# Attention block on one core: the next group's projections take places among this group's score strips, and the closing layer is cut into parts

## The chip, the cores and the metric

The kernel runs on one core of one Trainium2 chip. TensorE multiplies matrices into PSUM, VectorE, ScalarE and GpSimd do the elementwise work, and SyncE issues the transfers. The metric is the device time of one execution in microseconds (us). The profile calls the engines PE (PEld for its weight loads), DVE, ACT, POOL and SP.

## The reference

A block of a transformer on x of 1024 rows and 512 columns, in float32:

```
mod = silu(c) @ wmod                      # six rows of 512: sa, ca, ga, sb, cb, gb
h = layernorm(x) * (1 + ca) + sa
q, k, v = h @ dequant(qw_q, qw_k, qw_v)   # 4-bit codes, one scale per 128 rows; 32 query heads, 8 key heads of 128
q, k = rope(q), rope(k)
a = softmax(causal(q k^T / sqrt(128)))    # 4 query heads share one key head
x = x + ga' * ((a v) @ dequant(qw_o))
h = layernorm(x) * (1 + cb) + sb
y = h @ W_base^T + b + sum over the 2 best of 8 experts of p_e * 2 * B_e (A_e h)
out = x + gb' * y                         # the primed gates have |gate| >= 0.25
```

## The kernel before

**Groups.** The work is cut into 8 groups (`NKV`), one key head with its 4 query heads each. A group has 48 projection parts (`project`: 6 outputs, numbered j, keys 0, queries 1 to 4, values 5; two halves of 512 rows; 4 parts of the inner dimension, 2 matmuls each), then 48 score strips (`scores`, 3 matmuls each, since every operand is a rounded high part and a low rest), and for each of the 36 pairs of a query tile and a key tile a transposition of probabilities (`turn`), the parts `high` (ACT) and `low` (DVE, L1454), and `values` (3 matmuls, L1581 to L1583). After each second query tile come 8 `out` tasks (8 for a pair of tiles, 4 matmuls each, L1739 and L1740), which are added into `acc` by DVE (`add`, L1427) or by ACT and POOL (`sum`, L1000). Query tiles go in the order 7, 0, 6, 1, 5, 2, 4, 3 (`ORDER`).

**What a projection costs the other engines.** A part lands in PSUM. ACT scales the first of four into `proj_ring` (`first_part`), DVE adds the other three (`combine`, L1383). Then comes the rotation: DVE multiplies by the sine (`rotate`, L1397), ACT swaps the halves (`swap`), POOL multiplies by the cosine and adds (`rot_sum`, L962 and L966), ACT rounds (`rot_high`) and POOL takes the rest (`rot_low`, L955). `proj_ring` has 3 places; output j waits for `rot_low` of j - 3.

**The ring.** Projections and strips share 3 banks of PSUM (`ring`). Each waits until the user three places earlier has been read: by `max` on DVE (L1447), by `first_part` or by `combine`. In the list of places (`ITEMS`) all 48 projections of a group stand ahead of its 48 strips, so the projections of group n + 1 begin when the last strip of group n is out.

**Codes.** SP loads weight codes in 8 pieces a group into the two places of `w_int`: first the 4 output pieces of group n, then the 4 of the projections of group n + 1. POOL turns each into numbers (`codes_o` L986, `codes` L979), and a place is loaded again when it has.

**Order.** Every task has an engine, a cost in us and a list of what it waits for. `list_schedule` plays the program through with these, and writes out one fixed order for each engine; on the chip each engine takes its list in that order and waits by semaphores. On PE it holds two kinds in proportion, filling (`project`, `scores`) and others (`turn`, `turn_v`, `values`, `out`); `LEAD`, `PREFERENCE` and tables of favours shift its choices.

**The closing.** After group 7, the sums are turned and added to x (`acc_turn` L1750, `mix_add` L1434), normalised again, turned (`turn_h` L1594, two banks), scaled on ACT (`affine` L1068) and split into `h_high` and `h_low` (L955). For each half of 4 tiles (c = 0, 1) the router runs: `router` (12 matmuls), `logits_turn`, the choice of the two best on DVE (`top_in` and `top`, L1525 to L1551: 23 small instructions linked by waits, with an exponential on ACT between), `mix_turn` (L1817), `spread` (L1823), and `lora_mix`. `dense` (12 matmuls a tile), `lora` and `experts` follow, `bias` comes from POOL (L948), and `final` (L1571) on DVE adds a tile's result, which SP stores. `dense`, `lora` and `experts` use banks that are free after the last `acc_turn`.

## Time and profile before

| what | value |
|---|---|
| median of 3 runs | 1013.2 us (1012.6 to 1015.57) |
| the profiled execution, own time | 1010.18 us |
| its span, first to last instruction | 1008.4 us |
| PE busy | 958.2 us, 95% of the span |
| PE weight loads busy | 798.2 us, 79% |
| DVE busy | 900.8 us, 89% |
| ACT busy | 737.6 us, 73% |
| POOL busy | 766.0 us, 76% |
| mean granted clock of PE | 0.990 |

A matmul's record runs from its start to the end of its way through the array, so records of matmuls that follow each other overlap, and PE can be called busy without a gap while matmuls come late. The distance from start to start says how fast they come.

### The profile page before, as it was taken

The numbers are of one execution on the slowest core, as the hardware profiler recorded it, in microseconds if no ns is written. First come the engines' busy times: TensorE is split into PE (matmuls) and PEld (weight loads), VectorE is DVE, ScalarE is ACT, GpSimd is POOL, SyncE is SP. The second block draws the span as 40 slices with busy tenths as digits, with TensorE's granted clock in tenths as the row PEclk, the third lists the DMA queues.
The fourth block names the chain that finished last, engine by engine and source line by source line (L and its number), as shares of the span: only waits on it lengthen the run. The fifth ranks groups of instructions, "written<-read, shape, count | busy, mean of one in ns | idle before, by whom it ended". The sixth has DMA issues, their size and how long they took to land.

```text
span 1008.4 us, 17493 instructions
## 1 busy us (share of the span) xinstructions
PE 958.2 (95%) x5380; PEld 798.2 (79%) x5380; DVE 900.8 (89%) x2139; ACT 737.6 (73%) x1532; POOL 766.0 (76%) x739
## 2 busy tenths in 40 slices
PE   5899999999999999999999999999999999998698
PEld 3678877898778877888789877887789877886476
DVE  7989899989998999889998999889998999887653
ACT  3577887878777887788777887787877787778321
POOL 5776598759995799669985899579985999668630
PEclk9999999999999999999999999999999999999789
DMA  9422000020002100110002000110002001102001
GB/s 324 143 85 64 22 1 1 22 67 19 1 8 62 39 1 2 37 59 12 1 12 73 23 1 1 54 53 1 1 22 64 1 2 63 53 22 72 5 32 53
DMA packets 20877, 39.73 MB, mean 39 GB/s; under 512 B 3240, under 2 KB 6704, under 8 KB 20784
## 3 DMA queue, kind: packets, MB, share of 16 engines
q1 hardware_dynamic: 20784, 38.60, 12.2%
q8 instruction: 44, 0.72, 0.3%
q14 instruction: 49, 0.40, 0.1%
HBM read 36.50 MB, written 2.10 MB: 38 GB/s over the span
## 4 chain that ended last, share of the span: by engine, by line
PE 42%; POOL 34%; DVE 12%; issue 7%; ACT 4%; DMA 0%; POOLq 0%; SPq 0%; DVEq 0%; ACTq 0%
POOL acc L1000 10%; PE bank L1716 7%; POOL proj_f L966 6%; POOL proj_f L962 6%; POOL q_lo L955 5%; PE bank L1581 5%; PE bank L1583 4%; PE bank L1582 4%; PE ring L1700 4%; PE ring L1702 4%; PE ring L1701 4%; POOL prob L1007 3%; DVE prob L1447 2%; PE ring L1677 2%; PE bank L1739 2%
## 5 line engine op out<-in xcount | busy, mean ns | idle before, releaser
L1007 POOL TENSOR_SCALAR prob<-prob,inv_sum 128x1024 f32<-128x1024 f32 (+7 forms) x256 | 191.9, 757 | 141.5 <-DVE inv_sum L1408 138.4
L1159 ACT ACTIVATE prob<-prob,neg_max 128x1024 f32<-128x1024 f32 (+7 forms) x256 | 197.5, 774 | 52.3 <-DVE neg_max L1447 52.1
L1454 DVE TENSOR_TENSOR pt_lo<-bank,pt_hi 128x512 fp32r<-128x512 f32 x288 | 196.7, 683 | 16.2 <-ACT pt_hi L1056 14.7
L1056 ACT ACTIVATE pt_hi<-bank 128x512 fp32r<-128x512 f32 x288 | 170.9, 597 | 50.0 <-PE bank L1716 45.3
L1716 PE MATMUL bank<-ident,prob 128*128 128x128 f32 x1152 | 172.0, 274 | 5.7 <-POOL prob L1007 2.2
L1716 PEld LDWEIGHTS bank<-ident,prob 128*128 128x128 f32 x1152 | 137.8, 140 | 43.2 <-DVE pt_lo L1454 10.0
L1447 DVE CUSTOM_DVE_ANT_0 prob<-ring,mask 128x512 f32<-128x512 f32 (+5 forms) x256 | 133.7, 533 | 15.1 <-PE ring L1702 13.0
L1677 PE MATMUL ring<-h_hi,w_hi 128*128 128x512 f32 x336 | 140.5, 418 | 7.0 <-DVE w_f L1383 4.1
L1700 PE MATMUL ring<-k_hi,q_hi 128*128 128x512 f32 (+5 forms) x384 | 142.2, 370 | 1.5 <-DVE neg_max L1447 1.0
L1739 PE MATMUL bank<-ctx_hi,wo_codes 128*128 128x256 f32 x512 | 136.1, 294 | 5.2 <-DVE ctx_lo L1459 2.4
L1677 PE MATMUL ring<-h_lo,w_hi 128*128 128x512 f32 x336 | 132.3, 394 | 0.0
L1702 PE MATMUL ring<-k_hi,q_lo 128*128 128x512 f32 (+5 forms) x384 | 131.1, 341 | 0.0
L1701 PE MATMUL ring<-k_lo,q_hi 128*128 128x512 f32 (+5 forms) x384 | 130.8, 341 | 0.0
L1740 PE MATMUL bank<-ctx_lo,wo_codes 128*128 128x256 f32 x512 | 130.3, 284 | 0.0
L1383 DVE SCALAR_TENSOR_TENSOR proj_f<-ring,scales,proj_f 128x512 f32<-128x512 f32 x168 | 124.4, 740 | 5.3 <-PE ring L1677 4.4
L1581 PE MATMUL bank<-pt_hi,v_hi 128*128 128x512 f32 x288 | 121.2, 421 | 3.9 <-DVE pt_lo L1454 2.5
L1427 DVE SCALAR_TENSOR_TENSOR acc<-bank,scale_o,acc 128x256 f32<-128x256 f32 x256 | 110.8, 474 | 9.2 <-PE bank L1740 8.4
L1739 PEld LDWEIGHTS bank<-ctx_hi,wo_codes 128*128 128x128 f32 x512 | 98.5, 192 | 21.2 <-issue 11.1
L1583 PE MATMUL bank<-pt_hi,v_lo 128*128 128x512 f32 x288 | 114.0, 396 | 0.0
L1582 PE MATMUL bank<-pt_lo,v_hi 128*128 128x512 f32 x288 | 113.7, 395 | 0.0
L1740 PEld LDWEIGHTS bank<-ctx_lo,wo_codes 128*128 128x128 f32 x512 | 98.8, 193 | 4.5
L1000 POOL TENSOR_TENSOR acc<-acc,w_f 128x512 f32<-128x512 f32 x62 | 91.5, 1477 | 2.8 <-ACT w_f L1192 2.7
(181 smaller groups left out, 2173.1 us busy)
## 6 DMA issues: line engine op xcount, KB each, us to landing
w_int<-in_qkv_w SPq DMA_DIRECT2D x28, 384.0 KB, 3.0
w_int<-in_o_w SPq DMA_DIRECT2D x32, 256.0 KB, 2.6
acc<-in_mod_t SPq DMA_DIRECT2D x12, 512.0 KB, 7.0
prob<-in_hid SPq DMA_DIRECT2D x4, 512.0 KB, 5.4
out_x<-acc SPq DMA_DIRECT2D x8, 256.0 KB, 2.0
prob<-in_first_s SPq DMA_DIRECT2D x5, 256.0 KB, 8.5
cos_s<-in_hid SPq DMA_DIRECT2D x4, 256.0 KB, 2.7
sin_s<-in_hid SPq DMA_DIRECT2D x4, 256.0 KB, 3.5
```

The source lines that it names most:

```text
L1000: pool.tensor_tensor(share, share, part, ALU.add).then_inc(acc_c, 1)
L1007: ins = pool.tensor_scalar(probs(t, g), probs(t, g), inv_sum[:, u:u + 1], 1.0, ALU.mult, ALU.mult)
L1159: ins = act.activation(probs(t, h + i), probs(t, h + i), ACT.Exp, bias=neg_max[:, u:u + 1], scale=-1.0, accum_out=row_sum[:, u:u + 1])
L1454: dve.tensor_tensor(pt_lo[:, u, :], pt_ps[u][:, :], f32(pt_hi[:, u, :]), ALU.subtract).then_inc(pt_lo_done, 1)
L1581: pe.matmul(dst, left[0], right[0], start=start, stop=False)
L1677: mm = pe.matmul(project_at(j, u), w_hi[:, kt, j * HD:(j + 1) * HD], h[:, kt, c * CH:(c + 1) * CH], start=h is h_hi, stop=h is h_lo)
L1700: pe.matmul(dst, qh, k_hi[:, a:b], start=True, stop=False)
L1701: pe.matmul(dst, qh, k_lo[:, a:b], start=False, stop=False)
L1702: pe.matmul(dst, ql, k_hi[:, a:b], start=False, stop=True).then_inc(slot_filled, 1)
L1716: mm = pe.transpose(pt_ps[u][:, h * P:(h + 1) * P], probs(t, h, kb * P, (kb + 1) * P), ident[:, :])
L1739: pe.matmul(dst, codes, ctx_hi[:, p % 2, h, :], start=True, stop=False)
L1740: mm = pe.matmul(dst, codes, ctx_lo[:, p % 2, h, :], start=False, stop=True)
```

## The change

- One list of ring places for the whole program. Of group n + 1, the 24 parts of the keys and the first two queries (`AHEAD` = 3) stand among the strips of group n, two after three strips, from the 13th strip on (`ALONE` = 12); the other 24 stand behind the last strip, as before.
- The rounded keys and queries of group n + 1 go where those of group n lie, so `rot_high` of the outputs 0, 1 and 2 waits for the last strip of group n that reads them (`last_use`): for the keys, the last strip of all.
- Codes of the projections of group n + 1 are loaded and turned ahead of the output codes of group n.
- In the closing, `router`, `lora` and `dense` are planned in 4 parts each; the `dense` of the first three tiles (`SOON`) goes into a bank of the ring and is added by DVE on its own (`early`), ahead of `experts`, which then start a sum of their own; the `lora` of the first half goes into the router's bank.
- The choice of the two best needs 19 linked instructions instead of 23; its scratch is in PSUM for the most part, and the exponential runs beside the second search.
- `turn_h` has one bank in place of two; the second layer norm's `variance` moves from POOL to DVE; the planner's constants and tables are new.

The diff, cut to its core (`...` marks what is left out: the tables of favours, names that follow from the new list, dispatch):

```diff
-ITEMS = [("project", j, KT * c + kt) for j in range(PROJ) for c in range(2) for kt in range(KT)] + [("scores", t, u) for t, u in HEADS]
 RING = 3
-assert len(ITEMS) % RING == 0
-
-
-FIRST_ITEMS = [("project", j, KT * c + KT - 1) for j in range(PROJ) for c in range(2)] + ITEMS[2 * KT * PROJ:]
-assert len(FIRST_ITEMS) % RING == 0
-
-
-def user_before(item):
-
-    i = ITEMS.index(item)
-    return (*ITEMS[i - RING], 0 if i >= RING else 1)
+AHEAD, ALONE = 3, 12
+
+
+def ring_items():
+
+    items = [(0, "project", j, KT * c) for j in range(PROJ) for c in range(2)]
+    for n in range(NKV):
+        strips = [(n, "scores", t, u) for t, u in HEADS]
+        parts = [(n + 1, "project", j, u) for j in range(PROJ) for u in range(2 * KT)] if n < NKV - 1 else []
+        among = parts[:2 * KT * AHEAD]
+        for i, item in enumerate(strips):
+            items.append(item)
+            k = (len(strips) - ALONE, i + 1 - ALONE)
+            while among and len(among) * k[0] > 2 * KT * AHEAD * (k[0] - k[1]):
+                items.append(among.pop(0))
+        items += parts[2 * KT * AHEAD:]
+    return items
+
+
+ITEMS = ring_items()
+PLACE = {item: i for i, item in enumerate(ITEMS)}
+
+
+def ring_place(n, kind, a, b):
+
+    return PLACE[n, kind, a, b // KT * KT if (n, kind) == (0, "project") else b]
+
+
+def last_use(j):
+
+    return [(t, u) for t, u in HEADS if t == ORDER[-1] and j in (0, strip(t, u)[0] + 1)][-1]
...
 DENSE = ORDER
+SOON = 3
...
-        work.add("act", 0.54, "rot_high", j, c, [("rot_sum", j, c, 0)])
+        work.add("act", 0.54, "rot_high", j, c, [("rot_sum", j, c, 0), ("scores", *last_use(j), 1)])
...
-        work.add("pool", 0.15, "variance", t, n, [("aggregate", t, n, 0)])
-        work.add("pool", 0.47, "deviation", t, n, [("variance", t, n, 0)])
+        work.add(*(("dve", 0.12) if n else ("pool", 0.15)), "variance", t, n, [("aggregate", t, n, 0)])
+        work.add("pool", 0.5, "deviation", t, n, [("variance", t, n, 0)])
...
-        bank = ("affine", ORDER[i - DEPTH], 1, 0) if i >= DEPTH else ("max", *HEADS[-1], 0)
+        bank = ("affine", ORDER[i - 1], 1, 0) if i else ("max", *HEADS[-1], 0)
...
+    for i, (n, kind, a, b) in enumerate(ITEMS):
+        if n and i >= RING:
+            work[n, kind, a, b][2].append(reader(*ITEMS[i - RING]))
...
-        free = [("spread_copy", HALVES[i - 1], 0, 0)] if i else [("max", *HEADS[-1], 0)]
-        table.add("pe", 2.6, "router", c, 0, h + free + [("low_ffn", KT - 1, 0, 0)])
-        table.add("act", 0.7, "logits_copy", c, 0, [("router", c, 0, 0)])
+        free = [("lora_mix", HALVES[i - 1], 0, 0)] if i else [("max", *HEADS[-1], 0)]
+        for kt in range(KT):
+            table.add("pe", 0.66, "router", c, kt, h + free + [("low_ffn", KT - 1, 0, 0)])
+        table.add("act", 0.7, "logits_copy", c, 0, [("router", c, KT - 1, 0)])
         table.add("pe", 0.3, "logits_turn", c, 0, [("logits_copy", c, 0, 0)])
-        table.add("dve", 0.4, "top_in", c, 0, [("logits_turn", c, 0, 0)] + [("mix_turn", HALVES[0], 0, 0)] * i)
+        table.add("dve", 1.8, "top_in", c, 0, [("logits_turn", c, 0, 0)])
         table.add("act", 0.3, "top_exp", c, 0, [("top_in", c, 0, 0)])
-        table.add("dve", 4.2, "top", c, 0, [("top_exp", c, 0, 0)])
+        table.add("dve", 2.3, "top", c, 0, [("top_exp", c, 0, 0)] + [("mix_turn", HALVES[0], 0, 0)] * i)
         table.add("pe", 0.45, "mix_turn", c, 0, [("top", c, 0, 0)])
         table.add("act", 0.7, "mix_copy", c, 0, [("mix_turn", c, 0, 0)])
         table.add("pe", 0.9, "spread", c, 0, [("mix_copy", c, 0, 0)])
         table.add("act", 0.6, "spread_copy", c, 0, [("spread", c, 0, 0)])
-        table.add("pe", 2.6, "lora", c, 0, [("router", c, 0, 0), ("lora_mix", HALVES[0], 0, 0) if i else ("acc_turn", ORDER[-1], 0, 0)])
-        table.add("dve", 0.62, "lora_mix", c, 0, [("lora", c, 0, 0), ("spread_copy", c, 0, 0)])
+        for kt in range(KT):
+            table.add("pe", 0.66, "lora", c, kt, [("router", c, KT - 1, 0), ("acc_turn", ORDER[-1], 0, 0) if i else ("spread_copy", c, 0, 0)])
...
+        if i < SOON:
+            free = ("early", DENSE[i - 1], 0, 0) if i else ("max", *HEADS[-1], 0)
+        elif i < SOON + 4:
+            free = ("mix_add", ORDER[-4 + i - SOON], 0, 0)
+        else:
+            free = ("final", DENSE[SOON - 1], 0, 0)
+        for kt in range(KT):
+            table.add("pe", 0.66, "dense", t, kt, [("h_low", t, 1, 0), ("low_ffn", KT - 1, 0, 0), free] + [("acc_turn", ORDER[-1], 0, 0)] * (SOON <= i < SOON + 2))
+        room = [("dense", t, KT - 1, 0)]
+        if i < SOON:
+            table.add("dve", 0.6, "early", t, 0, [("dense", t, KT - 1, 0), ("bias", t, 0, 0)])
+            room = [("final", DENSE[i - 1], 0, 0) if i else ("early", DENSE[SOON - 1], 0, 0)]
+        table.add("pe", 0.65, "experts", t, 0, room + [("lora_low", POS[t] // 4, 0, 0), ("b_low", 0, 0, 0)])
         table.add("dve", 0.6, "final", t, 0, [("experts", t, 0, 0), ("bias", t, 0, 0)])
...
-NEAR, LATE, SETTLE = 0.45, 0.085, 27.4
-PREFERENCE, LEAD = 22.6, 5.8
...
+NEAR, LATE, SETTLE = 0.45, 0.085, 37.2
+PREFERENCE, LEAD = 5.7, 1
...
+        r_prob, *r_hot = (prob_64[:, 1216 + 32 * i:1248 + 32 * i].rearrange("p (t e) -> p t e", e=E) for i in range(3))
+        r_tmp, r_rest, r_second, r_share = (ring[:, 2, 32 * i:32 * i + 32].rearrange("p (t e) -> p t e", e=E) for i in range(2, 6))
+        r_ps = [ring[:, 2, 256 + REP * i:256 + REP * (i + 1)] for i in range(3)]
...
+        dense_ps = [ring[:, 1, :]] * SOON + [out_ps[0][:, :], ctx_ps[:, :], pt_ps[0][:, :], pt_ps[1][:, :], ring[:, 1, :]]
+        router_ps, lora_bank = ring[:, 2, :], [ring[:, 2, :], out_ps[1][:, :]]
...
             for lap in range(NKV - 1):
-                out_pieces(lap)
-                qkv_pieces(lap + 1)
+                qkv_pieces(lap + 1, (0, 1))
                 if lap + 2 < NKV:
                     sp.wait_ge(*((combined, input_part(lap, PROJ - 1, 2 * KT - 1)) if lap else (first_done, first_of(0, PROJ - 1, 1))))
                     load_scales(lap + 2)
+                qkv_pieces(lap + 1, (2, 3))
+                out_pieces(lap)
...
             def rope_high(n, j, c):
                 act.wait_ge(rot_sum, rope(n, 2 * j + c))
+                if n:
+                    act.wait_ge(slot_filled, slot_item(n - 1, "scores", *last_use(j)))
                 cols = slice(c * CH, (c + 1) * CH)
                 copy(tile_of(j)[0][:, cols], proj_ring[j % 3][:, cols], rot_hi)
...
+            def first_of_largest(dst, values, largest):
+
+                routed(dve.tensor_tensor(r_tmp, values, all_experts(largest), ALU.is_equal))
+                routed(dve.tensor_tensor(r_tmp, r_tmp, ranks, ALU.mult))
+                routed(dve.tensor_reduce(r_col[1], r_tmp, AX.X, ALU.max))
+                routed(dve.tensor_tensor(dst, r_tmp, all_experts(r_col[1]), ALU.is_equal))
 
             def top_in(c):
 
                 dve.wait_ge(logits_ps, half(c))
                 logits = router_ps[:, 0:REP * E].rearrange("p (t e) -> p t e", e=E)
                 routed(dve.tensor_reduce(r_col[0], logits, AX.X, ALU.max))
-                dve.tensor_tensor(r_exp, logits, all_experts(r_col[0]), ALU.subtract).then_inc(router_in, 1)
+                first_of_largest(r_hot[0], logits, r_col[0])
+                routed(dve.scalar_tensor_tensor(r_rest, r_hot[0], -1e30, logits, ALU.mult, ALU.add))
+                routed(dve.tensor_reduce(r_ps[0], r_rest, AX.X, ALU.max))
+                dve.tensor_tensor(r_col[2], r_ps[0], r_col[0], ALU.subtract).then_inc(router_in, 1)
 
             def top_two(c):
 
+                dve.wait_ge(router_in, half(c))
+                routed(dve.tensor_reduce(r_col[0], r_rest, AX.X, ALU.max))
+                first_of_largest(r_second, r_rest, r_col[0])
                 dve.wait_ge(router_exp, half(c))
-                routed(dve.tensor_reduce(r_col[0], r_exp, AX.X, ALU.add))
-                routed(dve.reciprocal(r_col[1], r_col[0]))
+                routed(dve.tensor_scalar(r_ps[1], r_col[2], 1.0, None, ALU.add))
+                routed(dve.reciprocal(r_ps[2], r_ps[1]))
+                routed(dve.tensor_tensor(r_col[3], r_col[2], r_ps[2], ALU.mult))
+                routed(dve.tensor_tensor(r_share, r_hot[0], all_experts(r_ps[2]), ALU.mult))
+                routed(dve.tensor_tensor(r_hot[1], r_second, all_experts(r_col[3]), ALU.mult))
                 if half(c) == 2:
                     dve.wait_ge(mix_t_ps, 1)
-                routed(dve.tensor_tensor(r_prob, r_exp, all_experts(r_col[1]), ALU.mult))
-                ranks = rank[:, 0:REP * E].rearrange("p (t e) -> p t e", e=E)
-                for i in range(2):
-                    src, top = (r_prob, r_exp)[i], r_col[2 + i]
-                    routed(dve.tensor_reduce(top, src, AX.X, ALU.max))
-                    routed(dve.tensor_tensor(r_tmp, src, all_experts(top), ALU.is_equal))
-                    routed(dve.tensor_tensor(r_tmp, r_tmp, ranks, ALU.mult))
-                    routed(dve.tensor_reduce(r_col[0], r_tmp, AX.X, ALU.max))
-                    routed(dve.tensor_tensor(r_hot[i], r_tmp, all_experts(r_col[0]), ALU.is_equal))
-                    if i == 0:
-                        routed(dve.scalar_tensor_tensor(r_exp, r_hot[0], -2.0, r_prob, ALU.mult, ALU.add))
-                routed(dve.tensor_tensor(r_col[0], r_col[2], r_col[3], ALU.add))
-                routed(dve.reciprocal(r_col[1], r_col[0]))
-                for i in range(2):
-                    routed(dve.tensor_tensor(r_col[2 + i], r_col[2 + i], r_col[1], ALU.mult))
-                    routed(dve.tensor_tensor(r_hot[i], r_hot[i], all_experts(r_col[2 + i]), ALU.mult))
-                dve.tensor_tensor(r_prob, r_hot[0], r_hot[1], ALU.add).then_inc(mix_done, 1)
+                dve.tensor_tensor(r_prob, r_share, r_hot[1], ALU.add).then_inc(mix_done, 1)
```

## Rows read from the trace of the kernel before

**Rows 1.** The page's first part: busy time of each engine over the span.

```profile
PE 958.2 (95%) x5380; PEld 798.2 (79%) x5380; DVE 900.8 (89%) x2139; ACT 737.6 (73%) x1532; POOL 766.0 (76%) x739
```

**Rows 2.** Busy time by stretch: stretch, length, then busy us and instructions by engine.

```profile
338.40:362.00 23.60, 23.60 (x143) 20.19 (x141) 22.82 (x40) 20.53 (x43) 21.81 (x19) 1.00 0.05 17
362.00:397.00 35.00, 33.24 (x168) 24.40 (x168) 34.75 (x54) 27.63 (x51) 33.60 (x26) 1.00 0.00 1
397.00:449.70 52.70, 52.43 (x322) 46.94 (x321) 47.08 (x155) 40.33 (x95) 36.26 (x44) 1.00 0.15 45
...
449.70:560.90 111.20, 109.23 (x630) 91.51 (x629) 104.56 (x247) 88.41 (x185) 91.60 (x87) 1.00 0.08 24
```

**Rows 3.** Timeline of PE: first projection matmul of two groups (start, us, what).

```profile
338.53 0.40 PE L1677 MATMUL ring<-h_hi,w_hi 128*128 128x512 f32 x1
...
449.80 0.40 PE L1677 MATMUL ring<-h_hi,w_hi 128*128 128x512 f32 x1
```

**Rows 4.** Timeline of PE, 386.08 to 388.37 us.

```profile
386.08 0.28 PE L1739 MATMUL bank<-ctx_hi,wo_codes 128*128 128x256 f32 x1
...
386.77 0.39 PE L1677 MATMUL ring<-h_hi,w_hi 128*128 128x512 f32 x1
...
387.70 0.60 PE L1716 MATMUL bank<-ident,prob 128*128 128x128 f32 x4
...
388.37 0.40 PE L1582 MATMUL bank<-pt_lo,v_hi 128*128 128x512 f32 x1
```

**Rows 5.** Groups of DVE's instructions, 449.7 to 560.9 us (busy, mean ns).

```profile
L1383 DVE SCALAR_TENSOR_TENSOR proj_f<-ring,scales,proj_f 128x512 f32<-128x512 f32 x24 | 17.7, 739 | 0.9 <-PE ring L1677 0.8
...
L1397 DVE TENSOR_TENSOR prob<-proj_f,sin_s 128x512 f32<-128x512 f32 x8 | 10.2, 1281 | 0.0
```

**Rows 6.** Groups of POOL's instructions in the same stretch.

```profile
L962 POOL TENSOR_TENSOR proj_f<-proj_f,cos_s 128x512 f32<-128x512 f32 x8 | 10.4, 1294 | 0.4 <-ACT rot_b L1056 0.4
```

**Rows 7.** Timeline of PE in the closing, with its idle time ahead in brackets.

```profile
944.01 0.40 PE L1583 MATMUL bank<-pt_hi,v_lo 128*128 128x512 f32 x1
951.96 1.02 PE L1817 MATMUL ring<-ident,prob 128*8 128x128 f32 x4 [7.55 <-DVE prob L1551]
...
953.20 0.41 PE L1739 MATMUL bank<-ctx_hi,wo_codes 128*128 128x256 f32 x1
953.41 0.41 PE L1740 MATMUL bank<-ctx_lo,wo_codes 128*128 128x256 f32 x1
...
965.07 1.07 PE L1750 MATMUL bank<-ident,acc 128*128 128x128 f32 x8 [1.02 <-DVE acc L1427]
...
1004.80 0.39 PE L1583 MATMUL bank<-k_hi,q_lo 128*128 128x512 f32 x1
```

**Rows 8.** Timeline of DVE and ACT in the closing.

```profile
941.99 0.18 DVE L1525 TENSOR_REDUCE small<-ring 128x4 f32<-128x32 f32 x1
...
944.75 0.58 ACT L1056 ACTIVATE ctx_hi<-bank 128x512 fp32r<-128x512 f32 x1
...
945.68 1.18 DVE L1541 TENSOR_TENSOR prob<-prob 128x32 f32<-128x32 f32 x1
...
951.82 0.68 DVE L1459 TENSOR_TENSOR ctx_lo<-bank,ctx_hi 128x512 fp32r<-128x512 f32 x1
...
953.87 1.73 DVE L1427 SCALAR_TENSOR_TENSOR acc<-bank,scale_o,acc 128x256 f32<-128x256 f32 x4 [0.91 <-PE bank L1740]
...
972.14 3.03 ACT L1068 ACTIVATE w_int<-ring,mod_col 128x128 f32<-128x128 f32 x8 [1.79 <-PE ring L1594]
...
988.02 0.19 DVE L1541 TENSOR_TENSOR prob<-prob 128x32 f32<-128x32 f32 x1
```

**Rows 9.** Busy time by stretch in the closing (after the engines: clock, DMA).

```profile
936.30:1008.40 72.10, 59.47 (x264) 46.11 (x264) 36.59 (x92) 16.02 (x35) 21.80 (x23) 0.88 0.08 30
944.40:965.10 20.70, 11.72 (x44) 8.83 (x44) 14.86 (x37) 4.14 (x9) 7.41 (x6) 0.59 0.00 0
```

**Rows 10.** Busy time by stretch, the opening up to the first strip.

```profile
0.00:64.60 64.60, 50.57 (x192) 37.98 (x193) 55.87 (x112) 33.82 (x53) 44.64 (x49) 0.97 0.61 207
```

More of the change, by code:

```diff
@@ L281, in program_tasks @@
         del work[0, "codes", kt, 0]
[L282 to L283 removed]
+    for i, (n, kind, j, u) in enumerate(ITEMS):
+        if n:
+            continue
+        room = [reader(*ITEMS[i - RING])] if i >= RING else []
         if kind == "scores":
[L285 to L286 removed]
+            work[0, "scores", j, u][2].extend(room)
             continue
@@ L397 @@
-TILE_FAVOUR = {"out/1": -1, "out/2": 24.5, "out/3": -0.8, "project/0": 10.7, "project/1": 1.1, "project/3": -0.4,
[5 rows of a table removed]
+NEAR, LATE, SETTLE = 0.45, 0.085, 37.2
+PREFERENCE, LEAD = 5.7, 1
+FAVOUR = {"add": -8.2, "codes": 19.3, "codes_o": 17.8, "combine": 0.5, "ctx_low": 12.4, "first_part": 6.2, "high_o":
+          3.8, "low": 2.5, "low_o": 4.2, "out": 2.1, "output": -5.3, "project": -1.4, "rot_high": -6.9, "rot_low":
+          1.1, "rotate": -18, "scale_o": 1.4, "scores": -0.7, "turn": 1.6}
+FIRST_FAVOUR = {"add": 0.1, "aggregate": 19.2, "columns": -1.1, "constants": 10.6, "ctx_high": 19.2, "ctx_low": 12.5,
+                "deviation": -22, "exp": 3.4, "first_part": 17.6, "gate_sign": 14.4, "high": 3.5, "high_o": 7.5,
+                "low": 15.6, "norm": 28.5, "normed": 13.3, "out": -2.2, "output": 8.8, "project": 7.6, "rot_high": -3,
+                "rot_low": -2.7, "rot_sum": 8.4, "scale_o": -8.2, "scales": 24.1, "silu": 4.9, "silu_exp": 0.4,
+                "silu_rows": -0.6, "sum": 7, "swap": -0.3, "turn": 2.3, "turn_rest": -1.3, "turn_x": 1.2, "v_high":
+                -0.3, "v_low": 1.7, "values": -8.3, "variance": 1.5, "w_high": 25.9, "w_scaled": 0.8, "x_full": 21.3,
+                "x_high": 33.9, "x_low_a": 1.9}
@@ new lines @@
+LAST_FAVOUR = {"acc_turn": 19.8, "add": -0.6, "affine": -8, "aggregate": 7, "b_high": -5.7, "b_low": 7.1, "bias": 6.1,
+               "codes": -13.5, "codes_o": -13.5, "combine": -9.5, "ctx_high": 5.6, "dense": -31, "deviation": -7.7,
+               "experts": -2, "first_part": -5.9, "gate_ffn": -3.7, "gate_lora": -0.3, "gate_rows": -15, "h_high":
+               -5.1, "h_low": -10, "high": 6.9, "high_o": -7.1, "inverse": -1.2, "logits_copy": 0.6, "lora": 3.6,
+               "lora_low": -3.2, "lora_mix": 12.9, "low": 12.8, "low_o": -10.9, "max": 6.6, "mix_add": -35.9,
+               "mix_copy": 2.8, "mix_gate": -16.3, "norm": -7.2, "out": 17.8, "output": 3.4, "project": 1.6,
+               "rot_low": -0.4, "router": -5, "scale_o": -2.6, "scales": -5.8, "scores": -10.6, "spread_copy": -9.6,
+               "sum": 19.3, "turn": 12.9, "turn_h": 12.8, "turn_v": -12.8, "v_high": -3.8, "values": -2.3}
@@ L1514, in work @@
                     final(a)
+                elif kind == "early":
+                    early(a)
+                elif kind == "variance":
+                    variance(a)
             wide = [P, REP, E]
```

265 lines of the change are left out of this document (123 added, 142 removed), and 14 rows, old and new, of the table TILE_FAVOUR.

## The prediction

> **What bounds the kernel now.** I read the page's busy shares first, then busy time by stretch, then timelines where a stretch stood out. The shares say that PE is nearly always busy (95%), with DVE close behind (89%) [rows 1]; but PE's records overlap, so 95% does not say that its matmuls come as fast as they can.
>
> By stretch, one group from the middle falls in two kinds [rows 2]. From 362 to 397 us, the second half of the projections, DVE is busy 34.75 of 35.00 us and PE's weight loads only 24.40 (70%). From 397 to 450 us, strips without projections, the weight loads fill 46.94 of 52.70 us (89%) and DVE 47.08 (89%). So the bound changes: DVE while projections run, PE while strips run, and each has slack while the other sets the pace. From 338 to 362 us both are dense at once: DVE 22.82 of 23.60 us (97%), PE without a gap.
>
> The next step is what PE would need if matmuls came without waits. A group repeats every 449.80 - 338.53 = 111.27 us [rows 3]. Six narrow matmuls of `out` take 386.77 - 386.08 = 0.69 us, 0.115 each; four of 512 columns take 387.70 - 386.77 = 0.93, 0.2325 each; a transposition of four tiles with what it delays behind it takes 388.37 - 387.70 - 0.2325 = 0.44 [rows 4]. A group has 96 projection matmuls (22.3 us), 108 of `values` (25.1), strips with as many columns as 108 such (25.1), 128 of `out` (14.7) and 38 transpositions (16.7): 103.9 us. So 7.4 us of a period are lost, and DVE is busy 104.56 of a period [rows 2]. The two needs are nearly equal, and neither explains 111.27; that they don't come together does.
>
> The closing is a third regime. After the last `values` at 944.01 PE stands 7.55 us, waiting for the end of the router's choice on DVE, and `out` then runs with 0.21 us between matmuls instead of 0.115 [rows 4, 7]. The context that `out` needs was rounded by ACT at 945.33, but its low part was taken by DVE at 951.82, since the choice stood ahead of it in DVE's list [rows 8]. The granted clock was 0.59 on the mean from 944.4 to 965.1 us [rows 9]: PE had stood, fell to 1.2 GHz and came back to 2.4.
>
> **The change, part by part.**
>
> *Projections among the strips.* Nothing is removed: 96 matmuls, 36 `combine`, 10 rotations stay in each of seven groups. DVE's slack beside the strips (5.62 us from 397 to 450, [rows 2]) meets the work that overfills it. Ends: nothing gained, or the period falls to DVE's own 104.56 us, 6.7 us a group. Between them I take what the chip already shows where both kinds run mixed: DVE at 97% of the time with PE dense [rows 2]. Then a period is 104.56 / 0.967 = 108.1 us, 3.14 us less; for seven groups 22.0 us (ends 0 and 47).
>
> In sentences of its own: the Trainium skill, page Perfetto Trace Analysis, section Optimization Strategy, advises to interleave stretches whose most contended engine differs; the two kinds of stretch above are such a case, and by its word alone the term could be anything up to the 47.
>
> *The new waits.* `rot_high` of the keys now waits for the last strip. Queued behind it on ACT are the `high` copies, for which DVE's `low` and PE's `values` wait, so a `rot_high` placed too early holds all three. Behind the last strip POOL owes 6 `rot_low`, and for outputs 3 and 4 four `rot_sum` of two instructions each and four `rot_low`: 18 instructions of 1.294 us [rows 6], 23.3 us, before the last query head's first strip of the next group can go. PE has 24 parts (11.2 us by [rows 4]) and 6 wide strips (4.2) of filling in that time, and `turn`, `values` and `out` for the rest. I price this at nothing, covered by those others (56.5 us a group from the counts above); if they run out, up to 23.3 - 15.4 = 7.9 us a group show. A ring place can now hold a projection behind a strip; its reader is the same DVE list, so that is in the 97%.
>
> *Codes and loads.* The same pieces, in another order; codes of the projections are turned when the values' parts are through. Past them SP's queue moves the output pieces of the group, which are needed only at the first `out`, two tiles later. With the new planner tables the opening may come out otherwise: PE is busy 50.57 of 64.60 us there [rows 10], so 14.0 are idle or waiting for inputs, and the parts' list is the same. I take 0, ends -3 and +3, a fifth of that idle.
>
> *The closing.* (a) The choice off `ctx_low`'s path: 951.82 - 945.33 = 6.5 us [rows 8]. (b) From about 952.6 (three matmuls ahead of 953.20) to 965.07 `out` went at half the clock [rows 7]. Four pairs of `add` of 1.73 us [rows 8], with the first matmuls and signals about 1 us, need 7.9 us on DVE; 12.4 - 7.9 = 4.5. (c) The stretch then lasts about 20.70 - 11.0 = 9.7 us, PE's own work in it at the full clock is half of 11.72 [rows 9], so 3.8 us are free for early `dense`, which no longer stands behind 965.07, where PE runs without a gap to 1005.2 [rows 7]. Sum 14.8. (d) DVE gets 19 instructions at 0.22 us (4.2) and three `early` adds at about 0.69 (2.1): 6.3 us. It idled 20.70 - 14.86 = 5.8 us in this stretch [rows 9], of which (b) uses up 4.5; 5.0 are left over, and I put half of that, 2.5, on the path. Net 12.3, taken as 12. Ends: 6.5, the choice alone; and 15.3, what PE has to give from 936.3 us on: 72.10 - 59.47 - 3.2 after its last matmul = 9.4 idle, plus 5.9 from the slow clock [rows 9]. The new waits here cost nothing in this sum: one bank for `turn_h` makes a tile wait for 1.5 us of ACT [rows 8], while `dense` keeps PE busy; an `early` waits for `bias` on POOL, an instruction of 1.29 us by its like [rows 6]; eight `variance` move to a DVE that is busy 36.59 of 72.10 us [rows 9].
>
> The 0.22 us of (d) need a word. In the first half's choice instructions took up to 1.18 us, in the second half's the same line took 0.19 [rows 8]. The first ran beside POOL, the second did not; the new chain keeps scratch in PSUM, and I take the undisturbed price. Disturbed, the chain would be as long as now, 4.4 us more, and half of that on the path.
>
> Two rules of the Trainium skill bear on this, and the sum does without them. SBUF — State Buffer, section Who interferes with whom, says that a DVE instruction with two SBUF inputs contends with GpSimd's reads, and one with a single SBUF input does not. By that rule none of the 19 is slowed, and the trace agrees so far: 1.18 against 0.19 for two SBUF inputs. VectorE: DVE Perf Modes, in its section on the TRN2 errata, speaks against the move: its table gives 62 cycles more to a PSUM source; by it some 14 instructions would cost 0.065 us more each, as an estimate, 0.9 us in all, and the sum would be 0.5 us worse. The trace does not agree: a reduce from PSUM took 0.18 us [rows 8].
>
> **The sum.** 1010.18 - 22.0 - 12 + 0 = 976.2 us by the profiled execution's own time, which stands 3.0 us below the median of the runs (1013.2). Against that median I say 979.
>
> **The rivals.**
> 1. *DVE stays the bound all through*: the strips' `max` and `combine` in one ring hold each other up, and only the closing gains: 1013.2 - 12 = 1001. For it: DVE's need, 104.56, is above PE's. Against it: 338 to 362 us.
> 2. *The closing keeps its time*: the planner again puts the choice ahead of `ctx_low`, only the groups gain: 1013.2 - 22 = 991. For it: the list is fixed beforehand, with costs of 1.8 and 2.3 us that POOL may stretch.
> 3. *The groups fall to DVE's need*: 1013.2 - 47 - 12 = 954. Against it: `rotate` at 1.281 us where `combine` of the same size takes 0.739 [rows 5] leaves DVE at POOL's mercy.
> 4. *The turn between groups stalls, slower than before*: POOL's 23.3 us behind the last strip come on top of its sums and probabilities, PE runs out of others and loses 4 us a group more than now: 1013.2 + 28 - 12 = 1029. It decides from 12 / 7 = 1.7 us a group lost net, which is 4.8 us of stall against the 3.14 gained. For it: POOL is busy 33.60 of 35.00 us from 362 to 397 [rows 2], on work of this kind. Against it: POOL has 16 us of slack from 397 to 450.
> 5. *Gain and stall cancel*: about 1013.
>
> **How the numbers follow.** Within 0.3% (3 us) a measurement of this kernel can't tell a change. Chances: forecast 0.62; rivals 1 to 5: 0.13, 0.08, 0.05, 0.08, 0.04. Faster is 0.62 + 0.13 + 0.08 + 0.05 = 0.88, same 0.04, slower 0.08. The likeliest alone: 979 between 962 and 996 (half of what the ends of both gains would add, 14 either way, and the opening's 3). To leave out no more than 2 in 10, the range takes in rivals 1 and 2: 958 to 1003; rivals 3, 4 and 5 (0.17) lie outside.
>
> **What would show it.** Right: the period near 108 us, no stretch with weight loads near 70%, projections' matmuls between strips; `ctx_low` within 1 us of ACT's rounding, no PE gap over 2 us and a granted clock near 1 in the closing, instructions of the choice all near 0.2 us. Wrong: PE waiting for `rot_low` or strips at a group's turn, ACT held at `rot_high`, DVE still over 98% with PE's loads near 70% through whole groups, or the gap at the choice still there.

## The result and the profile after

The changed kernel took 968.1 us (median of 4 runs, 966.2 to 970.7), the kernel before 1012.9 beside it: a ratio of 0.9559, 95% interval 0.9523 to 0.9596. The forecast was 979, in a range of 958 to 1003. The profiled execution of the changed kernel took 970.74 us with a span of 968.9. It is the slowest of its four, while the one profiled before the change (1010.18) stands below its median; so the two spans differ by 39.5 us and the two medians by 44.8.

First the page's busy shares after, which answer to [rows 1].

```profile
PE 933.2 (96%) x5380; PEld 799.5 (83%) x5380; DVE 883.5 (91%) x2142; ACT 730.1 (75%) x1532; POOL 762.1 (79%) x731
```

PE's records have 25.0 us less in all, although no matmul was taken out: what went, as I read it, is time in which matmuls followed each other slower than they can, which a busy share counts in. By stretch, busy time of the changed kernel (columns as in [rows 2]): the middle and the last part of the fifth group, then that group whole, from its first strip to the next group's, then the place in the closing where PE stood.

```profile
499.50:559.20 59.70, 59.61 (x362) 52.82 (x360) 57.03 (x154) 48.05 (x107) 46.99 (x50) 1.00 0.11 32
559.20:591.00 31.80, 31.80 (x187) 27.16 (x186) 31.23 (x54) 28.08 (x56) 31.13 (x26) 1.00 0.00 1
485.20:591.00 105.80, 105.71 (x630) 92.11 (x630) 101.69 (x246) 87.36 (x185) 91.69 (x87) 1.00 0.09 26
900.00:920.00 20.00, 14.53 (x76) 11.39 (x75) 16.29 (x32) 8.22 (x18) 14.54 (x13) 0.91 0.00 1
```

The reader is to see that the stretch with weight loads at 70% [rows 2] is gone: where projections run by themselves, from 559.2 us on, the loads fill 27.16 of 31.80 us (85%), and among the strips 88%. A group takes 105.80 us, where it took 111.20, and PE is idle for 0.09 of them. DVE needs 101.69 us for a group instead of 104.56. About half of these 2.87 us are in `rotate`, whose ten instructions took 1.28 us on the mean (eight) and 1.35 (two) before, and 1.11 and 1.25 after; the group of the eight, which answers to the second line of [rows 5]:

```profile
L1431 DVE TENSOR_TENSOR prob<-proj_f,sin_s 128x512 f32<-128x512 f32 x8 | 8.9, 1111 | 0.6 <-PE bank L1752 0.5
```

From the opening to the end: the first strip starts at 65.9 us instead of 64.6; from there to the last group's first strip it is 743.3 us (809.2 - 65.9) instead of 776.2; from there to the end 159.7 (968.9 - 809.2) instead of 167.6. So +1.3, -32.9 and -7.9, together the 39.5 us between the spans. The 32.9 are not seven times 5.4: the first of the seven periods takes 101.2 us and the last 112.4 (110.3 and 109.8 before), since work lies otherwise at both ends (PE has 550 and 671 instructions there, 606 and 626 before).

The closing, in a timeline of all four engines of the changed kernel (start, us, what, idle time ahead), answers to [rows 7, 8].

```profile
908.37 1.27 POOL L983 TENSOR_TENSOR k_lo<-prob,k_hi 128x512 fp32r<-128x512 f32 x1
909.11 5.72 DVE L1320 TENSOR_SCALAR prob<-acc,stats 128x512 f32<-128x512 f32 x1
909.60 2.50 POOL L976 TENSOR_TENSOR acc<-acc,prob 128x512 f32<-128x512 f32 x2
910.50 0.40 PE L1632 MATMUL ring<-w_hi,h_lo 128*128 128x512 f32 x1
912.06 1.26 POOL L983 TENSOR_TENSOR h_lo<-w_int,h_hi 128x512 fp32r<-128x512 f32 x1
913.28 1.26 POOL L976 TENSOR_TENSOR acc<-acc,prob 128x512 f32<-128x512 f32 x1
914.75 0.68 DVE L1488 TENSOR_TENSOR pt_lo<-bank,pt_hi 128x512 fp32r<-128x512 f32 x1
915.48 0.79 PE L1630 MATMUL bank<-pt_hi,v_hi 128*128 128x512 f32 x1 [4.59 <-DVE pt_lo L1488]
917.17 0.60 ACT L1084 ACTIVATE ctx_hi<-bank 128x512 fp32r<-128x512 f32 x1 [6.01 <-PE bank L1632]
917.80 0.69 DVE L1493 TENSOR_TENSOR ctx_lo<-bank,ctx_hi 128x512 fp32r<-128x512 f32 x1 [0.69 <-ACT ctx_hi L1084]
919.44 0.28 PE L1775 MATMUL bank<-ctx_hi,wo_codes 128*128 128x256 f32 x1
919.56 0.28 PE L1776 MATMUL bank<-ctx_lo,wo_codes 128*128 128x256 f32 x1
```

The choice's gap of 7.55 us is gone, `ctx_lo` follows ACT's rounding at once (917.17 + 0.60, then 917.80), and `out` runs with 0.12 us from matmul to matmul. But a stall that was not forecast stands just ahead: a `normed` took 5.72 us beside POOL's unbroken row of instructions, the `pt_lo` behind it in DVE's list came that much later, and PE stood 4.59 us and came back at half the clock (0.79 us for a matmul that takes 0.40).

A second stall that was not forecast stands at the end. Timeline of PE there, then the busy time of its last matmuls (columns as above):

```profile
960.29 0.77 PE L1630 MATMUL bank<-k_hi,q_hi 128*128 128x512 f32 x1 [2.89 <-DVE q_lo L1603]
...
964.70 0.63 PE L1631 MATMUL ring<-k_lo,q_hi 128*128 128x512 f32 x1
965.12 0.63 PE L1632 MATMUL ring<-k_hi,q_lo 128*128 128x512 f32 x1
```

```profile
960.30:965.80 5.50, 5.45 (x12) 3.77 (x12) 2.09 (x4) 0.00 (x0) 0.00 (x0) 0.50 0.25 95
```

The last 12 matmuls are `experts`. They wait 2.89 us for the low part of what `lora_mix` gives in the second half (`q_lo`), and then start 0.43 us apart, at a granted clock of 0.50. In the kernel before, PE waited 0.2 us for that low part, and its last matmuls started 0.23 us apart. A wait of 2.9 us stands there in every run below but `consts_old` (1.3 us), and no run tried to remove it.

### The profile page after: what moved, and what is told of

It is laid out like the page before. It is cut to its first block, busy times and chain, and to the rows that moved or that the text cites. A ratio compares the mean times of both kernels' runs of the same rounds, so it can differ in the third digit from the quotient of the medians.

```text
span 968.9 us, 17564 instructions
## 1 busy us (share of the span) xinstructions
PE 933.2 (96%) x5380; PEld 799.5 (83%) x5380; DVE 883.5 (91%) x2142; ACT 730.1 (75%) x1532; POOL 762.1 (79%) x731
## 4 chain that ended last, share of the span: by engine, by line
PE 57%; POOL 17%; DVE 13%; issue 7%; ACT 4%; DMA 0%; POOLq 0%; SPq 0%; DVEq 0%; ACTq 0%
PE ring L1716 9%; PE bank L1752 8%; PE bank L1630 5%; PE bank L1631 5%; PE bank L1632 5%; PE ring L1736 4%; PE ring L1737 4%; PE ring L1738 4%; POOL acc L1028 4%; POOL q_lo L983 4%; PE bank L1775 4%; PE bank L1776 3%; POOL prob L1035 3%; DVE prob L1481 2%; POOL proj_f L990 2%
## 5 line engine op out<-in xcount | busy, mean ns | idle before, releaser
L1035 POOL TENSOR_SCALAR prob<-prob,inv_sum 128x1024 f32<-128x1024 f32 (+7 forms) x256 | 201.4, 793 | 98.9 <-DVE inv_sum L1442 95.2
L1752 PE MATMUL bank<-ident,prob 128*128 128x128 f32 x1152 | 168.6, 273 | 4.1 <-DVE pt_lo L1488 2.8
L1736 PE MATMUL ring<-k_hi,q_hi 128*128 128x512 f32 (+5 forms) x384 | 137.5, 358 | 2.4 <-DVE neg_max L1481 2.4
L1716 PE MATMUL ring<-h_hi,w_hi 128*128 128x512 f32 x336 | 138.4, 412 | 0.4 <-DVE proj_f L1417 0.4
L1775 PE MATMUL bank<-ctx_hi,wo_codes 128*128 128x256 f32 x512 | 131.7, 286 | 1.1 <-DVE acc L1461 0.4
L1776 PE MATMUL bank<-ctx_lo,wo_codes 128*128 128x256 f32 x512 | 128.1, 279 | 0.0
L1632 PE MATMUL bank<-pt_hi,v_lo 128*128 128x512 f32 x288 | 113.9, 395 | 0.0
L1775 PEld LDWEIGHTS bank<-ctx_hi,wo_codes 128*128 128x128 f32 x512 | 96.4, 188 | 8.8 <-issue 2.4
L1776 PEld LDWEIGHTS bank<-ctx_lo,wo_codes 128*128 128x128 f32 x512 | 96.4, 188 | 4.4
L994 POOL TENSOR_TENSOR proj_f<-proj_f,rot_b 128x512 f32<-128x512 f32 x64 | 83.3, 1302 | 10.8 <-ACT rot_b L1084 3.4
```

The source lines that it names most:

```text
L1035: ins = pool.tensor_scalar(probs(t, g), probs(t, g), inv_sum[:, u:u + 1], 1.0, ALU.mult, ALU.mult)
L1716: mm = pe.matmul(project_at(n, j, u), w_hi[:, kt, j * HD:(j + 1) * HD], h[:, kt, c * CH:(c + 1) * CH], start=h is h_hi, stop=h is h_lo)
L1736: pe.matmul(dst, qh, k_hi[:, a:b], start=True, stop=False)
L1752: mm = pe.transpose(pt_ps[u][:, h * P:(h + 1) * P], probs(t, h, kb * P, (kb + 1) * P), ident[:, :])
L1775: pe.matmul(dst, codes, ctx_hi[:, p % 2, h, :], start=True, stop=False)
L1776: mm = pe.matmul(dst, codes, ctx_lo[:, p % 2, h, :], start=False, stop=True)
```

## The experiments

Two questions: which part of the change gave the groups' 32.9 us, and why the closing gave 7.9 instead of 12. Periods below are from the first strip of the fifth group to that of the sixth, 111.2 us before the change and 105.8 after.

### How many projections among the strips

```diff
-AHEAD, ALONE = 3, 12
+AHEAD, ALONE = 0, 12      (ahead0; 1 in ahead1, 2 in ahead2)
```

> The changed kernel with no projection among the strips (all 96 behind the last strip), everything else kept: new planner tables, order of codes and loads, closing. Theory (the placement gives what the groups gained): the middle periods come back from 105.7 us to 110 to 112, as before the change, and the time from 968 to between 995 and 1005. Rival (the planner's new tables and the order of the codes gave it): the periods stay under 107 and the time under 978. Something in between would split the gain.

> The changed kernel with only the keys' 8 parts (of 24) among the strips, the queries' behind the last strip. Theory (DVE's slack beside the strips takes the work bit by bit): a third of the gain, periods of 109 to 110 us, time 985 to 993. Rival (a first small overlap is enough): periods under 107, time under 975. Rival (it needs all three to close the DVE-bound stretch): periods over 110.5.

> The changed kernel with 16 of the 24 parts among the strips (the keys and one query). With none the middle periods were 112.4 us and with 8 parts 113.4, with all 24 105.7. Theory (a stretch bound by DVE is left until nearly all parts are placed, and the tables fit the full placement alone): 108 to 112 us a period, 980 to 1000 in all. Rival (half way there is enough): under 107, time under 975.

Measured: with none 1019.5 us (ratio to before 1.0059, 1.0035 to 1.0083), period 112.4; with 8 parts 1007.9 (0.9966, 0.9947 to 0.9986), period 113.4; with 16 parts 993.6 (0.9823, 0.9788 to 0.9858), period 109.1. With none, the theory holds: the gain is lost whole, and the time comes out 15 us above the range that was expected. The profile of that run shows the old picture in the part behind the last strip, DVE busy 97% and weight loads 76%:

```profile
571.00:625.40 54.40, 51.48 (x278) 41.31 (x276) 53.03 (x87) 44.23 (x83) 47.45 (x37) 1.00 0.00 1
```

The dose is not in proportion: the first third gives this period nothing, as the last rival of `ahead1` had it (its time is some 12 us below that with none all the same, gained in other groups and the closing), and 16 parts lie where the theory of `ahead2` put them. Whether that lies in the placement or in an order of work that was fitted to the full one, the next three tell.

### The planner's constants and tables

```diff
-NEAR, LATE, SETTLE = 0.45, 0.085, 37.2
-PREFERENCE, LEAD = 5.7, 1
+NEAR, LATE, SETTLE = 0.45, 0.085, 27.4
+PREFERENCE, LEAD = 22.6, 5.8
...
```

In `consts_old` these lines alone go back; in `old_tables` the four tables of favours too; in `ahead0_old` all of it, and AHEAD is 0.

> The changed kernel with the planner's constants and tables of the kernel before; the placement of the projections, the order of codes and the closing as changed. Theory (the placement itself gives the groups' gain, the tables only trim it): middle periods of at most 108.5 us, time 970 to 992. Rival (without tables made for it the placement gives nothing): periods of 110 us and over, time over 1000.

> No projection among the strips and the constants and tables of the kernel before; the closing and the order of codes and loads as changed. Theory (what the run without projections among the strips lost against the kernel before, 112.4 against 111.2 us a period, is the tables' misfit; the closing's gain stands by itself): periods of 110.5 to 111.7 us, time 998 to 1008. Rival (the new order of the codes costs something, hidden by the placement): periods of 112 us or more, time over 1010.

> The changed kernel with its own tables of favours, and only the three constants SETTLE, PREFERENCE and LEAD of the planner from the kernel before (how strictly PE alternates between filling and others). Theory (these constants shape the order that makes the placement pay): periods of over 109 us, time over 990. Rival (the favours of single operations do it): periods under 107 us, time under 980.

Measured, with the two runs from above:

| among the strips | constants | favours | period | time | ratio to before |
|---|---|---|---|---|---|
| 0 of 24 | old | old | 112.0 | 1013.7 | 1.0025 (1.0009 to 1.0041) |
| 24 of 24 | old | old | 113.9 | 1014.5 | 1.0044 (1.0022 to 1.0066) |
| 0 of 24 | new | new | 112.4 | 1019.5 | 1.0059 (1.0035 to 1.0083) |
| 24 of 24 | old | new | 112.0 | 1015.8 | 1.0028 (1.0009 to 1.0046) |
| 24 of 24 | new | new | 105.8 | 968.1 | 0.9559 (0.9523 to 0.9596) |

My theory for `old_tables` fell, and its rival stands: the placement without the order that was made for it gives nothing, nor does that order's set of constants and favours without the placement. The theory for `consts_old` holds: with the favours kept, the three constants alone take the whole gain away. Not tried is an order searched anew for the old placement; so the table shows that placement and order belong together, and not what a better order alone could give. Busy time by stretch (the period; the strips with projections among them; the rest) in `consts_old`, and the rest in `old_tables`:

```profile
515.80:627.80 112.00, 107.96 (x630) 91.51 (x629) 101.85 (x247) 88.12 (x184) 91.42 (x87) 1.00 0.09 25
515.80:593.20 77.40, 74.46 (x434) 63.25 (x433) 68.51 (x190) 57.75 (x126) 57.90 (x60) 1.00 0.12 35
593.20:627.80 34.60, 33.50 (x198) 28.25 (x198) 33.34 (x58) 30.37 (x59) 33.52 (x27) 1.00 0.00 1
```

```profile
588.40:623.50 35.10, 31.42 (x176) 25.44 (x175) 32.35 (x53) 29.39 (x56) 34.20 (x29) 1.00 0.01 2
```

In `consts_old` DVE needs 101.85 us, as in the changed kernel, but PE is idle 4.04 of 112.00 us, 2.94 of them while projections run among the strips, where neither DVE (89%) nor POOL (75%) is full. So no engine is full there. The waits of PE in this period, as the trace lists them, are short ones behind several instructions: 1.3 us for `pt_lo` on DVE (two), 1.1 for `acc` on DVE (two), 1.0 for `prob` on POOL (one). That such late instructions make up the loss is argued, not shown. In `old_tables` POOL is left with 34.20 of the last 35.10 us and PE's loads are at 72%. That is like the turn of rival 4, but PE's waits there are for `pt_lo` on DVE and `w_f` on ACT (1.6 us each), and none for `rot_low` or a strip, which was to be rival 4's sign. The third run has a miss of its own: I expected 998 to 1008 for the old constants and favours without placement, and its time of 1013.7 and its period of 112.0 us, 0.8 above the kernel before, meet the numbers of its rival. Whether the new order of codes and loads costs that, or the old tables don't fit it, was not tried apart.

### What sets the period now

```diff
-product(ctx_ps[:, :], (v_hi[:, kb, :], v_lo[:, kb, :]), (pt_hi[:, u, :], pt_lo[:, u, :]),
-        kb == 0, kb == t).then_inc(pv_done, 1)
+pe.matmul(ctx_ps[:, :], v_hi[:, kb, :], pt_hi[:, u, :], start=kb == 0, stop=False)
+pe.matmul(ctx_ps[:, :], v_hi[:, kb, :], pt_lo[:, u, :], start=False, stop=kb == t).then_inc(pv_done, 1)
```

```diff
-a = proj_ring[j % 3][:, c * CH:(c + 1) * CH]
+a = proj_ring[j % 3][:, c * CH:c * CH + CH // 2]
...
-dve.scalar_tensor_tensor(a, project_at(n, j, u), scales
+dve.scalar_tensor_tensor(a, project_at(n, j, u)[:, 0:CH // 2], scales
```

> The changed kernel without the product of the values' low parts: 36 of 108 matmuls of values a group are left out (in all groups), 8.4 us of PE's need; the same order on the other engines. Theory (after the change DVE's need of 101.7 us a period, at 96 to 97 per cent of the time, sets the period): middle periods still 104.5 to 105.7 us. Rival (PE's own need of 103.9 us sets it): periods fall to 98 to 103 us.

> The changed kernel with combine on half of its columns (the other half of each projection keeps only its first part): 36 instructions a period of about 0.47 instead of 0.74 us, some 9 us off DVE's need; the same order on every engine. Theory (DVE sets the period): periods fall from 105.7 to PE's need, 103.9 to 104.8 us. Rival (PE, or the chains between the engines, set it): they stay at 105.2 to 105.8 us.

Measured, with two runs each: 943.1 us, period 102.3, and 959.1 us, period 104.9. Only the periods are compared, since the closing of both runs lacks the held `normed` (next part). The period's rows, `pe_less` first:

```profile
473.90:576.20 102.30, 101.13 (x595) 84.25 (x594) 99.16 (x246) 86.65 (x185) 91.81 (x87) 1.00 0.09 27
```

```profile
480.70:585.60 104.90, 104.90 (x630) 92.45 (x629) 95.12 (x245) 87.69 (x185) 91.84 (x87) 1.00 0.09 26
```

My theory, DVE as the bound, fell: with 8.4 us off PE the period falls by 3.5, into the rival's range, and DVE then stands at 99.16 of 102.30 (97%). 6.57 us off DVE (101.69 to 95.12) shorten it by only 0.9; that period, 104.9, lies between the two forecasts, 0.1 above the theory's, and PE is then busy without a break. So PE sets most of the period of the changed kernel; DVE still costs some 0.9 us of it, and is the next bound, some 3.5 us lower. The two needs are still within some 3 us of each other, but now they come together.

### The held `normed`

```diff
-dve.tensor_scalar(x, src, mean, rstd, ALU.subtract, ALU.mult)
+dve.scalar_tensor_tensor(x, src, mean, rstd.to_broadcast([P, H]), ALU.subtract, ALU.mult)
```

```diff
 def bias(t):
-    pool.wait_ge(ln_normed, ln(t, 1))
+    pool.wait_ge(ln_normed, max(ln(t, 1), ST + 6 if POS[t] >= 2 else 0))
```

> The changed kernel, where the second layer norm's scaling on DVE takes the scale as a broadcast second tensor instead of a second scalar; the same order on every engine. Theory (the 5.72 us of one such instruction at 909.11 was DVE held off by POOL's back-to-back instructions, a matter of this form of instruction): each of the eight takes 0.6 to 1.4 us, the 4.59 us gap of PE behind pt_lo shrinks to under 1 us, no matmul at half clock there, time 3 to 6 us less, 962 to 965. Rival (that instruction was late for another reason, or another wait takes its place): the gap stays over 3 us, time 967 to 970.

> The changed kernel, where POOL's bias additions of three tiles wait for the sixth normed on DVE, so that POOL pauses before it; the same order on every engine. Theory (the 5.72 us of this normed was DVE held until POOL's back-to-back instructions made a pause): it takes under 1.5 us, the 4.59 us gap of PE behind pt_lo shrinks to under 1 us, and the time falls by 3 to 5 us, to 963 to 965. Rival (POOL is not what held it): it still takes over 5 us. Rival (the pause only moves the wait: POOL's later work then holds the end): the gap goes, and the time stays at 967 to 969.

Measured: with the other form 967.9 us (0.9564, 0.9532 to 0.9596), no change, and the same `normed`, the sixth, took 5.99 us:

```profile
912.33 5.99 DVE L1321 SCALAR_TENSOR_TENSOR prob<-acc,stats 128x512 f32<-128x512 f32 x1
```

That it was a matter of the first form is refuted. With a pause in POOL, nothing else altered, 963.4 us (0.9527, 0.9498 to 0.9555). Timeline of DVE and POOL, then busy time of the same place as above, of this version:

```profile
907.72 1.28 POOL L983 TENSOR_TENSOR k_lo<-prob,k_hi 128x512 fp32r<-128x512 f32 x1
908.46 0.82 DVE L1320 TENSOR_SCALAR prob<-acc,stats 128x512 f32<-128x512 f32 x1
909.21 0.68 DVE L1488 TENSOR_TENSOR pt_lo<-bank,pt_hi 128x512 fp32r<-128x512 f32 x1
909.37 2.54 POOL L976 TENSOR_TENSOR acc<-acc,prob 128x512 f32<-128x512 f32 x2 [0.36 <-DVE prob L1320]
...
914.46 0.19 DVE L1591 TENSOR_TENSOR prob<-ring,prob 128x32 f32<-128x32 f32 x1
```

```profile
900.00:920.00 20.00, 18.90 (x106) 14.54 (x107) 16.21 (x46) 9.66 (x20) 16.53 (x15) 1.00 0.00 1
```

POOL pauses for 0.36 us, the `normed` takes 0.82 us, PE has no gap there, its granted clock stays at 1.00, and POOL's own work comes out early enough. A POOL that has to wait for this `normed` cannot pass it over, and the stall is gone. By its span this version is 7.0 us shorter than the changed kernel (961.9 against 968.9), 6.3 of them in the closing, though it only adds a wait. By the medians it is 4.7 us: its four runs (962.9 to 963.7) lie below the four of the changed kernel (966.2 to 970.7), but the two were measured apart, and their intervals against the kernel before overlap a little, so by these alone the two are not told apart.

POOL's unbroken row is not the whole cause, though. In `dve_less`, which leaves the closing as it is in the changed kernel and has no added wait, the same `normed` starts 0.74 us behind the start of the same `k_lo`, as in the changed kernel; POOL makes no pause, and it takes 0.82 us:

```profile
901.17 1.28 POOL L983 TENSOR_TENSOR k_lo<-prob,k_hi 128x512 fp32r<-128x512 f32 x1
901.91 0.82 DVE L1320 TENSOR_SCALAR prob<-acc,stats 128x512 f32<-128x512 f32 x1
902.42 2.72 POOL L976 TENSOR_TENSOR acc<-acc,prob 128x512 f32<-128x512 f32 x2
905.09 1.29 POOL L983 TENSOR_TENSOR h_lo<-w_int,h_hi 128x512 fp32r<-128x512 f32 x1
```

So it does in `pe_less` (0.81 us) and `ahead1` (0.82), while it was held in the changed kernel, in `normed_stt` and in `choice_sbuf` (5.73). In these six traces without the added wait, DVE thus came in between two of POOL's instructions three times and was passed over by all of them three times. What decides it was not found, and since one execution of each kernel was traced, how often it happens is open too. `dve_less` agrees with the pause on what the stall costs: its closing takes 153.6 us (955.4 - 801.8), against 153.4 with the pause and 159.7 in the changed kernel.

### The choice

```diff
-r_tmp, r_rest, r_second, r_share = (ring[:, 2, 32 * i:32 * i + 32].rearrange("p (t e) -> p t e", e=E) for i in range(2, 6))
-r_ps = [ring[:, 2, 256 + REP * i:256 + REP * (i + 1)] for i in range(3)]
+r_tmp, r_rest, r_second, r_share = (prob_64[:, 1216 + 32 * i:1248 + 32 * i].rearrange("p (t e) -> p t e", e=E) for i in range(3, 7))
+r_ps = [prob_64[:, 1440 + REP * i:1440 + REP * (i + 1)] for i in range(3)]
```

```diff
+dve.remove((LAST, "ctx_low", ORDER[-1], 0))
+dve.insert(dve.index((LAST, "top", HALVES[0], 0)) + 1, (LAST, "ctx_low", ORDER[-1], 0))
```

> The changed kernel with the router's choice's scratch in SBUF, as it was before the change, instead of PSUM; the same order on every engine. Theory (with two SBUF inputs those instructions are slowed beside POOL): some of the first half's take 0.4 to 1.2 us instead of 0.16 to 0.20, its chain is 3 to 5 us longer, and time is 1 to 3 us more, 969 to 971. Rival (POOL is not in the way there now, or dense covers it): every instruction under 0.25 us, or the chain longer and the time the same within 1 us.

> The version in which POOL's bias additions wait (963.4 us), with the last context's low part moved behind the second half of the choice in DVE's list, nothing else moved. Theory (the choice ahead of ctx_low stands on the path of out, instruction by instruction): ctx_low 2.2 to 2.8 us later, PE idle for about as long before out, and 1.5 to 4 us more in all, 965 to 967. Rival (dense covers it): no gap over 1 us, time 962.5 to 964.5.

Measured: scratch in SBUF, 969.1 us (0.9568, 0.9538 to 0.9598), no difference; the chain is 2.1 us longer and not 3 to 5. DVE and POOL in that run:

```profile
919.93 0.19 DVE L1587 TENSOR_TENSOR prob<-prob 128x32 f32<-128x32 f32 x1
920.12 1.28 POOL L983 TENSOR_TENSOR h_lo<-w_int,h_hi 128x512 fp32r<-128x512 f32 x1 [5.78 <-ACT h_hi L1084]
920.16 1.29 DVE L1588 TENSOR_TENSOR prob<-prob,small 128x32 f32<-128x32 f32 x1
921.36 1.27 POOL L976 TENSOR_TENSOR acc<-acc,prob 128x512 f32<-128x512 f32 x1
921.49 1.20 DVE L1591 TENSOR_TENSOR prob<-prob 128x32 f32<-128x32 f32 x1
```

Both halves of the claim are there: the two instructions that fell beside POOL took 1.29 and 1.20 us, and the others came while POOL stood, so they were not slowed. POOL had run dry before, while the chain behind the held `normed` came late (5.78 us idle ahead of `h_lo`); with the pause, where the `normed` was not held, POOL works on. In the version with POOL's pause, all of the choice lies beside POOL (from 909.8 to 914.65 us), with its scratch in PSUM, and takes 0.16 to 0.20 us an instruction.

With `ctx_low` behind the choice it is 966.1 us (0.9545, 0.9522 to 0.9568), span 964.6 against 961.9. `ctx_lo` starts at 914.46 instead of 911.63, and PE waits for it once; its line of the waits in that run (us in total, times, longest):

```profile
PE bank L1779 <- DVE ctx_lo L1497: 1.9, 1, 1.9
```

From the last common point ahead of it, the start of PE's turn of the accumulator (900.94 us here, 900.42 in the version without the move), `ctx_lo` starts 2.31 us later (13.52 against 11.21), and PE's last matmul 2.05 us later (59.82 against 57.77). So the choice's place ahead of `ctx_low` costs 2.1 us in these two traces, as the theory had it in kind, and `dense` covers only some 0.3 us of it. By the runs alone the two versions are not told apart, since their intervals overlap. The other 0.5 to 0.6 us between the spans arose earlier, where another `normed` was held, for 2.56 us against 1.28, with the same lists up to there.

## Why the prediction came out as it did

**Range and direction** held, and the time came out 11 us below. In the sum's own terms: groups -22.0 forecast, -32.9 measured; closing -12, -7.9; opening 0, +1.3. These differ by 5.5 us in all, the distance of the profiled execution (970.74) from the 976.2 of the sum; the other half of the 11 lies in where the two profiled executions stand against their medians.

**The groups.** The mechanism was right: the stretch bound by DVE dissolved, projections and strips fill each other's slack, and no wait at `rot_high` or at the turn between groups shows. The size was off in the step "a period is 104.56 / 0.967 = 108.1", which took DVE as the bound and its need as fixed. The need fell to 101.69, half of it in `rotate`, which, as I read it, met less of POOL; and it is not the bound: PE is, for the most part, whose need I had worked out as 103.9 from single spacings [rows 4]; the run with less DVE work shows 104.9. The 1.9 us between 103.9 and 105.8 is all that is lost now by that count, where it was 7.4. That DVE's share came out as assumed (101.69 of 105.8, 96%, against 96.7%) is luck, since DVE does not set the time. Rival 3, a period of 104.56, was nearer to 105.8 than the forecast, but its time of 954 was not nearer, and its bound was the wrong one.

**What the prediction did not price** is the order. It took the placement as the cause and named the new tables for the opening alone; the runs show that the placement with the old order gains nothing (1014.5 us). The Trainium skill's advice in Perfetto Trace Analysis, section Optimization Strategy, to interleave stretches with different contended engines, was thus right here only with lists that bring each result in time: no run with the old constants gained from it. Of rival 4 no run with all 24 parts among the strips shows the sign, PE waiting for `rot_low` at the turn.

**The closing.** Steps (a) and (b) came as forecast, and so did the price of (d): `ctx_lo` 0.03 us behind ACT's rounding, `out` at full clock, choice instructions near 0.2 us. Two of the signs of being right failed, no PE gap over 2 us and a granted clock near 1. What failed is "The new waits here cost nothing in this sum", or rather that no step named either stall: the `normed` with 4.59 us of gap and some matmuls at half clock, and the wait of 2.89 us for `q_lo` with the last matmuls at half clock, where `dense`, moved ahead, no longer fills PE's time (this reason is read from the order of PE's work; no run tests it). With POOL's pause the closing, from the last group's first strip to the end, takes 153.4 us (961.9 - 808.5), 14.2 less than before: the forecast 12.3 and its upper end of 15.3 enclose it, though the second stall is still in it, which is luck in part. A sign of the first stood in the kernel before too, a `normed` of 1.44 us at 923.86 where another takes 0.55; it is not among the rows of the prediction. Term (d) put 2.5 us for the choice's new work on the path; PE waits 0.3 us for the choice's result in the version with the pause, and the changed kernel's list of waits has none for it.

**The opening** at +1.3 lies within the 3 us given.

## What to carry to other kernels

Where two engines' needs are nearly equal, the gap between the period and the larger need is the gain to be had, and a new place for the work brings it only together with the instruction order: test the two apart, in all four combinations. Before forecasting a stage, look for the instructions in it whose longest is several times their shortest, and what ran beside them; here a wait put into the neighbour's list removed a stall that another form of the instruction did not. And compare a second trace before blaming the order of the lists: with the same lists the same instruction took 5.72 us and 0.82.
